# Counting the picked tokens in bf16, with gates made later, both rank parities in one operation, and expert 0's tokens signalled alone

## The chip, the cores and the metric

The kernel runs on one core of a Trainium2 chip. The metric is the device time of one execution in microseconds (us). Times are medians of several runs, and one further execution was taken with the hardware profiler.

## The reference

The input is x of 4 x 512 tokens with 128 features. It goes through a mixture-of-experts stage, a scan stage, and the same mixture-of-experts stage again:

```python
x = x + 0.5 * ffn(layernorm(x))      # stage k = 0
x = x + scan(layernorm(x))
x = x + 0.5 * ffn(layernorm(x))      # stage k = 1

# ffn: the experts choose their tokens
xn = x_flat * rsqrt(mean(x_flat**2) + EPS) * norm_weight
probs = softmax(xn @ router_w.T + router_b)
gates, idx = top_k(probs.T, cap)          # 8 experts, cap = 256 of 2048 tokens
xe = xn[idx]
hmid = gelu(einsum('ech,efh->ecf', xe, fc1_w) + fc1_b)     # 128 -> 512
ye = einsum('ecf,ehf->ech', hmid, fc2_w) + fc2_b           # 512 -> 128
out = zeros.at[idx].add(ye * gates); gate_sums = zeros.at[idx].add(gates)
out = out / maximum(gate_sums, 1e-9)
```

The scan stage does nine steps of a sine and cosine layer on shifted copies of the sequence, then a product and a projection. The change doesn't touch it.

## The kernel before

The code is written by hand, engine by engine. Each engine has its own program with explicit semaphores, and nothing is reordered. The order of the work is the order of the code, and a wait holds back all that stands behind it on its engine.

**A mixture-of-experts stage** runs twice, as k = 0 and k = 1, with all engines in the same order:

1. VectorE (DVE) makes the inverse roots and the softmax. TensorE (PE) transposes the widened probabilities into four PSUM banks, `quad`.
2. DVE and ScalarE (ACT) search each expert's 256th largest probability bit by bit, in 7 rounds (`DIGITS`). In a round both count tokens above 16 candidates, and PE adds up with the matrix `same_bf`, in bf16 (L1145).
3. The picks, all on DVE with four sums by PE in between. The layout is (expert, tile) on 128 partitions and a tile's 128 tokens along the row. DVE counts at the last three candidates (`low_cnt`, L838), PE sums them (L1148), DVE fixes the threshold and marks tokens `above` and `equal` (L848, L850) with their counts in `tile_cnt`. PE sums the counts (L1151, L1152) while DVE scans `equal_rank` (L853). DVE then marks `picked` (L861), makes `gates_t` (L864) and scans `rank` (L865), while PE sums the picks of the tiles before (L1155) into `first_slot`. DVE writes the ranks for odd and for even experts (`ranks_bf`, two operations of L870) and the one-hot `owner` of each slot (L874). The matrices of the four sums are f32 constants in `cf`, and so are the counts.
4. Slots to tokens: 16 small matmuls (L1172) gather the ranks of each slot. DVE counts them for six experts in groups of two experts (one `token_f` copy L882, four `before` operations L884, one `token_i` L893 with a signal on `token`), and ACT does the last two experts.
5. GpSimd (POOL) gathers the chosen rows from DRAM by 16 indirect DMAs, two per expert (L522, function `gather`), and waits ahead of each expert for the signal `token`. Then come 16 indirect scatters with addition into two accumulators in DRAM (L534, function `scatter`); each expert's pair waits for that expert's outputs (`y`) and for earlier scatters into the same accumulator.
6. Beside that PE transposes the rows (`take`, L1183), multiplies (`fc1` L1192, `fc2` L1206), ACT does the gelu and DVE adds the bias and multiplies by the gate (`output`, L915 and L919). Ahead of `take(0)` PE waits once for all signals on `token`.
7. The SyncE queue (SP) reads the accumulators back once the scatters have landed, and PE adds them to x with the inverse gate sums on diagonals (`add_acc`, L1229).

`chain.mark` counts an operation of DVE on its own semaphore, `chain.wait` waits for all so far, and `link` is both. `keep_warm` (L1095) issues matmuls whose result nobody uses.

Of the kernel before, what the change touches and what calls it, by code (L numbers as in the profile page):

```python
# [21 lines left out]
P = 128  # L22
TOKENS = BATCHES * SEQ
TILES = TOKENS // P
# [4 lines left out]
CT = CAP // P  # L29
# [12 lines left out]
LOW = 3  # L42
# [73 lines left out]
def build(nc, x, x_t, attn_w, attn_b, freq_w, freq_b, out_w, out_b, proj_w, proj_b, proj_wt, identity,  # L116
          router_wt, router_b, blob, fc2_b, const_f, const_i, out):
    ctx = ExitStack()
    with ctx:
        def sb(name, shape, dt=F32):  # L120
            return ctx.enter_context(nc.sbuf_tensor(name, shape, dt))
# [53 lines left out]
        low_reached = sb("low_reached", [P, LOW, P], BF16)  # L175
        low_cnt = sb("low_cnt", [P, LOW])
        low_ok = sb("low_ok", [P, LOW])
# [10 lines left out]
        ranks_bf = sb("ranks_bf", [P, 2, P], BF16)  # L188
        tile_cnt = sb("tile_cnt", [P, 3])
        allowed = sb("allowed", [P, 1])  # L190
# [3 lines left out]
        gates_t = sb("gates_t", [P, P])  # L194
        same_bf = sb("same_bf", [P, P], BF16)
        before = sb("before", [P, EXPERTS * CT, P], BF16)
        token_in = sb("token_in", [P, EXPERTS * CT])
# [281 lines left out]
        def _(pool):  # L479
# [37 lines left out]
            def gather(f, k, e):  # L517

                pool.wait_ge(f["token"], e // 2 + 1)
                for c in range(CT):  # L520
                    n = e * CT + c
                    nc.gpsimd.indirect_dma_start(  # L522
                        out=taken[:, e, c, :], out_offset=None, in_=rows_dram[k],
                        in_offset=bass.IndirectOffsetOnAxis(ap=token_i[:, n:n + 1], axis=0))\
                      .then_inc(s_taken[e], 16)
# [176 lines left out]
        def _(dve):  # L702
# [88 lines left out]
            def ffn_dve(k):  # L791
# [71 lines left out]
                dve.wait_ge(f["pcnt"], k + 1)  # L863
                nc.vector.tensor_tensor(gates_t[:, :], prob_t[:, :], picked[:, :], ALU.mult).then_inc(f["gates"], 1)  # L864
                link(nc.vector.tensor_tensor_scan(rank[:, :], picked[:, :], picked[:, :], 0.0, ALU.add, ALU.bypass))  # L865
                dve.wait_ge(f["pcnt_ps"], k + 1)
                first_slot = bank[1][:, 16:17]

                for par in range(2):
                    nc.vector.tensor_scalar(ranks_bf[:, par, 0:P - 1], rank[:, 0:P - 1], first_slot,  # L870
                                            const("parity")[:, par:par + 1], ALU.add, ALU.mult)
                link(nc.vector.tensor_tensor(picked_end[:, :], first_slot, tile_cnt[:, 2:3], ALU.add))
                link(nc.vector.tensor_scalar(own[:, :], const("slot"), picked_end[:, :], None, ALU.is_lt))
                nc.vector.scalar_tensor_tensor(owner[:, :], const("slot"), first_slot, own[:, :],  # L874
                                               ALU.is_ge, ALU.mult).then_inc(f["owner"], 1)

                for n in range(4):
                    cols = slice(4 * n, 4 * n + 4)
                    if n < 3:
                        dve.wait_ge(f["rank_ps"], n + 1)  # L880
                        ranks = quad[:, n, :].rearrange("p (m t) -> p m t", t=P)
                        chain.mark(nc.vector.tensor_copy(token_f[:, cols], ranks[:, :, P - 1]))  # L882
                        for m in range(2 * CT):
                            chain.mark(nc.vector.tensor_scalar(  # L884
                                before[:, 4 * n + m, 0:P - 1], ranks[:, m, 0:P - 1],
# [3 lines left out]
                    else:  # L889
                        dve.wait_ge(f["token_act"], k + 1)  # L890
                        link(nc.vector.tensor_scalar(token_in[:, cols], token_in[:, cols], 0.5, (P - 1) / 2,
                                                     ALU.mult, ALU.add))
                    nc.vector.scalar_tensor_tensor(token_i[:, cols], token_in[:, cols], float(TILES),  # L893
                                                   token_f[:, cols], ALU.mult, ALU.add).then_inc(f["token"], 1)

# [51 lines left out]
            dve.wait_ge(s_const, 16 * 3)  # L947
            nc.vector.tensor_copy(ranks_bf[:, :, P - 1], const("base"))
            nc.vector.tensor_scalar(same_bf[:, :], const("same"), const("later"), None, ALU.mult).then_inc(s_setup, 1)
            ffn_dve(0)  # L950


# [132 lines left out]
        def _(pe):  # L1085
# [13 lines left out]
            def ffn_pe(k):  # L1099
# [43 lines left out]
                for d in range(DIGITS):  # L1143
# [3 lines left out]
                pe.wait_ge(f["low"], LOW)  # L1147
                nc.tensor.matmul(bank[1][:, 24:24 + LOW], const("same"), low_cnt[:, :], start=True, stop=True)\  # L1148
                    .then_inc(f["low_ps"], 1)
                pe.wait_ge(f["cnt"], k + 1)  # L1150
                nc.tensor.matmul(bank[1][:, 8:9], const("same"), tile_cnt[:, 0:1], start=True, stop=True)  # L1151
                nc.tensor.matmul(bank[1][:, 9:10], const("below"), tile_cnt[:, 1:2], start=True, stop=True)\  # L1152
                    .then_inc(f["cnt_ps"], 1)
                pe.wait_ge(f["pcnt"], k + 1)
                nc.tensor.matmul(bank[1][:, 16:17], const("below"), tile_cnt[:, 2:3], start=True, stop=True)\  # L1155
                    .then_inc(f["pcnt_ps"], 1)
                if k == 0:
# [4 lines left out]
                    nc.tensor.matmul(bank[3][:, 48:48 + EXPERTS], mean_of[:, :], lin_rb[:, :], start=True, stop=True)  # L1162
                pe.wait_ge(f["gates"], k + 1)
                nc.tensor.matmul(bank[3][:, 0:TILES], gates_t[:, :], const("tile_of"), start=True, stop=True)\
                    .then_inc(f["gsum_ps"], 1)

                pe.wait_ge(f["owner"], k + 1)
                for e in range(EXPERTS):
# [6 lines left out]
                    if e % 2:  # L1175
                        ins.then_inc(f["rank_ps"], 1)

                def take(e):
# [33 lines left out]

                pe.wait_ge(f["token"], 4)
                take(0)
# [218 lines left out]
```

## Time and profile before

| | us |
|---|---|
| median of 3 runs | 335.78 |
| lowest and highest | 334.62, 336.43 |
| the profiled execution, its own time | 337.08 |
| its span, first to last instruction | 335.3 |

| engine | busy us | share |
|---|---|---|
| PE, matmuls | 254.2 | 76% |
| VectorE | 196.3 | 59% |
| ScalarE | 161.4 | 48% |
| GpSimd | 116.5 | 35% |

The page cuts the span into 40 slices of 8.4 us. In its line of PE's granted clock, 9 or more means the full 2.4 GHz and 5 means 1.2 GHz:

```profile
PE   7870043999919999999999999999820318999365
DVE  3749874233402846888888888888878761342001
POOL 2299706778860000000000000000095047788800
PEclk9696555899975999999999999999985557999969
```

Stage k = 0 fills the first 13 slices or so, the scan stage the next 14, and stage k = 1 the rest. In both stages of experts the digits of PE fall to 0 while DVE's stay at 4 to 8, and then POOL's stay at 7 or 8 for long. That is the search and the picks, and then the gathers and scatters.

### The profile page before, as it was taken

What the parts mean: (1) busy time and instruction counts of PE and PEld (TensorE: products, weight loads), DVE (VectorE), ACT (ScalarE), POOL (GpSimd) and SP (SyncE); (2) the same over time, 40 slices, a digit from 0 to 9 for tenths busy, and PEclk for the clock granted to TensorE, in tenths of its full rate; (3) what the DMA queues carried; (4) which work ended last, traced back from release to release, by engine and by line L of the source; (5) the groups of instructions that cost most, each with busy time, mean ns of one, the idle gap of its engine ahead of it and who ended that gap; (6) DMA issues with size and microseconds to landing.
All of it is one profiled execution on the core that took longest, in us unless ns stands there. A gap on an engine that the chain in (4) does not pass through costs nothing.

```text
span 335.3 us, 5813 instructions
## 1 busy us (share of the span) xinstructions
PE 254.2 (76%) x1956; PEld 188.9 (56%) x1956; DVE 196.3 (59%) x692; ACT 161.4 (48%) x378; POOL 116.5 (35%) x125
## 2 busy tenths in 40 slices
PE   7870043999919999999999999999820318999365
PEld 3640042899708766666666666667420206999164
DVE  3749874233402846888888888888878761342001
ACT  1036411774300586777777777781356034833000
POOL 2299706778860000000000000000095047788800
PEclk9696555899975999999999999999985557999969
DMA  6894951223456000000000000000002012223476
GB/s 186 216 413 187 353 210 44 59 54 36 38 93 191 0 2 1 2 2 0 2 2 0 2 2 2 0 2 2 1 25 109 0 26 54 56 46 35 37 198 189
DMA packets 15080, 24.12 MB, mean 72 GB/s; under 512 B 3024, under 2 KB 9040, under 8 KB 14544
## 3 DMA queue, kind: packets, MB, share of 16 engines
q1 hardware_dynamic: 9744, 15.26, 14.0%
q0 software_dynamic: 5312, 8.52, 11.7%
q8 instruction: 16, 0.26, 0.3%
q14 instruction: 8, 0.07, 0.1%
HBM read 14.21 MB, written 9.57 MB: 71 GB/s over the span
## 4 chain that ended last, share of the span: by engine, by line
PE 51%; DVE 17%; POOL 11%; DMA 9%; issue 7%; ACT 2%; SPq 1%; POOLq 1%; DVEq 0%
POOL acc L534 9%; PE quad L1264 6%; PE bank L1336 6%; PE quad L1319 6%; PE pair L1319 6%; DVE compared L802 5%; PE quad L1267 5%; PE quad L1192 4%; PE pair L1206 3%; PE quad L1229 3%; DMA acc<-y_gated,token_i 3%; PE bank L1095 3%; DMA acc_sb<-acc 3%; DMA tok_t<-in_x_t 2%; DMA taken<-rows,token_i 2%
## 5 line engine op out<-in xcount | busy, mean ns | idle before, releaser
L496 POOL COPY prob_wide<-normed 128x512 f32<-128x512 f32 x2 | 1.3, 662 | 145.1 <-DVE normed L778 145.1
L534 POOL DMA_INDIRECT acc<-y_gated,token_i x32 | 45.2, 1412 | 9.7 <-issue 9.1
L522 POOL DMA_INDIRECT taken<-rows,token_i x32 | 30.6, 955 | 35.4 <-DVE token_i L893 26.2
L611 ACT ACTIVATE hidden<-quad,weights 128x256 f32<-128x256 f32 x64 | 26.1, 470 | 33.8 <-PE quad L1192 33.5
L1192 PE MATMUL quad<-taken_t,weights 128*128 128x256 f32 x128 | 34.1, 414 | 1.4 <-DVE taken_t L907 1.2
L1229 PE MATMUL quad<-acc_sb,diag 128*128 128x128 f32 x128 | 21.0, 335 | 17.1 <-DMA acc_sb<-acc 17.1
L1206 PEld LDWEIGHTS pair<-weights,hidden 128*128 128x128 f32 x256 | 30.8, 192 | 0.7
L1229 PEld LDWEIGHTS quad<-acc_sb,diag 128*128 128x128 f32 x128 | 19.8, 244 | 19.6 <-issue 16.9
L1206 PE MATMUL pair<-weights,hidden 128*128 128x128 f32 x256 | 30.8, 275 | 0.0
L1192 PEld LDWEIGHTS quad<-taken_t,weights 128*128 128x128 f32 x128 | 25.4, 210 | 5.9 <-DVE taken_t L907 2.6
L915 DVE TENSOR_TENSOR y_sum<-pair,fc_bias 128x256 f32<-128x256 f32 x16 | 6.8, 425 | 36.8 <-PE pair L1206 36.8
L630 ACT ACTIVATE phase<-quad,freq_col 128x256 f32<-128x256 f32 x36 | 17.0, 473 | 18.2 <-PE quad L1267 18.2
L510 POOL TENSOR_SCALAR normed<-xres,mv,newton 128x128 f32<-128x128 f32 x32 | 24.9, 785 | 0.0
L1336 PE MATMUL bank<-cf,q_tok 128*128 128x128 f32 x144 | 23.6, 286 | 0.4 <-DVE gated L1051 0.4
L1264 PE MATMUL quad<-q,freq_sb 128*64 128x256 f32 x144 | 23.5, 404 | 0.0
L999 DVE SCALAR_TENSOR_TENSOR frac<-turns,phase 128x256 f32<-128x256 f32 x36 | 15.3, 426 | 11.9 <-ACT turns L633 11.4
L1267 PE MATMUL quad<-q,freq_sb 128*64 128x256 f32 x144 | 21.7, 379 | 0.0
L1095 PE MATMUL bank<-ones 128*128 128x512 bf16 x70 | 20.7, 461 | 1.1 <-POOL ones L482 1.1
L1319 PEld LDWEIGHTS pair<-out_w_sb,waves 64*128 64x128 f32 x288 | 17.5, 187 | 7.1 <-ACT waves L679 7.1
L1319 PEld LDWEIGHTS quad<-out_w_sb,waves 64*128 64x128 f32 x288 | 17.5, 187 | 6.6 <-ACT waves L679 6.2
L1319 PE MATMUL quad<-out_w_sb,waves 64*128 64x128 f32 x288 | 20.9, 285 | 0.0
L1319 PE MATMUL pair<-out_w_sb,waves 64*128 64x128 f32 x288 | 20.9, 285 | 0.0
(205 smaller groups left out, 484.0 us busy)
## 6 DMA issues: line engine op xcount, KB each, us to landing
weights<-in_blob SPq DMA_DIRECT2D x8, 514.0 KB, 8.8
acc<-acc_sb POOLq DMA_DIRECT2D x4, 1024.0 KB, 9.6
acc_sb<-acc SPq DMA_DIRECT2D x16, 256.0 KB, 4.0
rows<-normed SPq DMA_DIRECT2D x4, 544.0 KB, 2.9
xres<-in_x SPq DMA_DIRECT2D x4, 256.0 KB, 5.0
tok_t<-in_x_t SPq DMA_DIRECT2D x4, 256.0 KB, 6.3
out<-xres SPq DMA_DIRECT2D x4, 256.0 KB, 2.7
fc_bias<-in_fc_b SPq DMA_DIRECT2D x1, 512.0 KB, 5.7
```

Source lines behind the costliest of these rows:

```text
L510: ins = nc.gpsimd.tensor_scalar(normed[:, g, 0:C], xres[:, g, :], mv[:, g, 0:1], newton[:, 1, g:g + 1], ALU.subtract, ALU.mult)
L522: nc.gpsimd.indirect_dma_start(out=taken[:, e, c, :], out_offset=None, in_=rows_dram[k], in_offset=bass.IndirectOffsetOnAxis(ap=token_i[:, ...
L534: nc.gpsimd.indirect_dma_start(out=acc_dram[k][e % 2], out_offset=bass.IndirectOffsetOnAxis(ap=token_i[:, n:n + 1], axis=0), in_=y_gated[: ...
L611: ins = nc.scalar.activation(hidden[:, e % 2, ft, :], quad[:, 2 * (e % 2) + half, t * CAP:(t + 1) * CAP], ACT.Gelu, bias=weights[:, e, FF ...
L1095: nc.tensor.matmul(bank[1], ones3[:, :], ones3[:, :].rearrange("p (a m) -> p a m", a=1).to_broadcast([P, TPB, P]), start=True, stop=True)
L1192: ins = nc.tensor.matmul(quad[:, 2 * (e % 2) + ft // 2, (ft % 2) * CAP:(ft % 2 + 1) * CAP], weights[:, e, ft * P:(ft + 1) * P], taken_t[:, ...
L1206: ins = nc.tensor.matmul(bank[2 + e % 2][:, c * P:(c + 1) * P], hidden[:, e % 2, ft, c * P:(c + 1) * P], weights[:, e, FF + ft * C:FF + (f ...
L1229: ins = nc.tensor.matmul(quad[:, b, t * C:(t + 1) * C], diag[:, g, :], acc_sb[:, par, g, :], start=False, stop=par == 1 and t == TPB - 1, ...
L1264: nc.tensor.matmul(quad[half * NF:(half + 1) * NF, b % 2, 0:HALF], freq_sb[:, 1, :], q[:, b, PAD + half * HALF:PAD + (half + 1) * HALF], s ...
L1267: ins = nc.tensor.matmul(quad[half * NF:(half + 1) * NF, b % 2, 0:HALF], freq_sb[:, 0, :], q[:, b, PAD + half * HALF - shift:PAD + (half + ...
L1319: nc.tensor.matmul(z_ps[:, half, t * P:(t + 1) * P], waves[rows, b % 2, wave, t * P:(t + 1) * P], out_w_sb[rows, wave, :], start=t == 0 an ...
L1336: ins = nc.tensor.transpose(bank[b % 2][:, t * P:(t + 1) * P], q_tok[:, b % 2, t, :], ident)
```

## The change

It has four parts, the same for both k.

- **Counts in bf16.** `low_cnt` and `tile_cnt` become bf16. The matrices `same` and `below` get bf16 copies in a new tile `sum_bf`, made once at the start by two casts on DVE. The four sums of PE are then matmuls of bf16 by bf16.
- **Gates later.** DVE makes `gates_t` behind `owner`, and PE makes its product with `tile_of` behind the 16 rank matmuls.
- **Ranks in one operation.** One `scalar_tensor_tensor` over 2 x 127 columns takes the place of two `tensor_scalar` over 127, with `rank` and `parity` read by broadcast.
- **Expert 0 alone.** The first group of two experts gives two signals: one after the counts of expert 0, one after those of expert 1. There are five signals on `token`. POOL waits for 1, 2, 3, 3, 4, 4, 5, 5 of them ahead of its eight experts, and PE waits for 5.

```diff
-        low_cnt = sb("low_cnt", [P, LOW])
+        low_cnt = sb("low_cnt", [P, LOW], BF16)
...
-        tile_cnt = sb("tile_cnt", [P, 3])
+        tile_cnt = sb("tile_cnt", [P, 3], BF16)
...
+        sum_bf = sb("sum_bf", [P, 2, P], BF16)
...
-                pool.wait_ge(f["token"], e // 2 + 1)
+                pool.wait_ge(f["token"], e + 1 if e < 2 else e // 2 + 2)
...
                 dve.wait_ge(f["pcnt"], k + 1)
-                nc.vector.tensor_tensor(gates_t[:, :], prob_t[:, :], picked[:, :], ALU.mult).then_inc(f["gates"], 1)
                 link(nc.vector.tensor_tensor_scan(rank[:, :], picked[:, :], picked[:, :], 0.0, ALU.add, ALU.bypass))
                 dve.wait_ge(f["pcnt_ps"], k + 1)
                 first_slot = bank[1][:, 16:17]
 
-                for par in range(2):
-                    nc.vector.tensor_scalar(ranks_bf[:, par, 0:P - 1], rank[:, 0:P - 1], first_slot,
-                                            const("parity")[:, par:par + 1], ALU.add, ALU.mult)
+                nc.vector.scalar_tensor_tensor(
+                    ranks_bf[:, :, 0:P - 1],
+                    rank[:, 0:P - 1].rearrange("p (a t) -> p a t", a=1).to_broadcast([P, 2, P - 1]), first_slot,
+                    const("parity").rearrange("p (e a) -> p e a", a=1).to_broadcast([P, 2, P - 1]), ALU.add, ALU.mult)
...
+                nc.vector.tensor_tensor(gates_t[:, :], prob_t[:, :], picked[:, :], ALU.mult).then_inc(f["gates"], 1)
+
+                def tokens(cols):
+                    nc.vector.scalar_tensor_tensor(token_i[:, cols], token_in[:, cols], float(TILES),
+                                                   token_f[:, cols], ALU.mult, ALU.add).then_inc(f["token"], 1)
...
                         for m in range(2 * CT):
+                            if n == 0 and m == CT:
+                                chain.wait()
+                                tokens(slice(0, CT))
...
-                    nc.vector.scalar_tensor_tensor(token_i[:, cols], token_in[:, cols], float(TILES),
-                                                   token_f[:, cols], ALU.mult, ALU.add).then_inc(f["token"], 1)
+                    tokens(slice(CT, 2 * CT) if n == 0 else cols)
...
+            nc.vector.tensor_copy(sum_bf[:, 0, :], const("same"))
+            nc.vector.tensor_copy(sum_bf[:, 1, :], const("below"))
...
-                nc.tensor.matmul(bank[1][:, 24:24 + LOW], const("same"), low_cnt[:, :], start=True, stop=True)\
+                nc.tensor.matmul(bank[1][:, 24:24 + LOW], sum_bf[:, 0, :], low_cnt[:, :], start=True, stop=True)\
...
-                pe.wait_ge(f["token"], 4)
+                pe.wait_ge(f["token"], 5)
```

The sums of L1151, L1152 and L1155 are changed as that of L1148 is.

On DVE, from the mark of the picked tokens to the first tokens of slots, the program before has these rows (the tile names are those above; a row's line is that of its own kernel):

```order
L861 SCALAR_TENSOR_TENSOR picked,tile_cnt<-picked_eq,above 128x128
L864 TENSOR_TENSOR gates_t<-prob_t,picked 128x128
L865 SCALAR_TENSOR_TENSOR rank<-picked 128x128
L870 TENSOR_SCALAR ranks_bf<-rank,bank,cf 128x127 x2
L872 TENSOR_TENSOR picked_end<-bank,tile_cnt 128x1
L873 TENSOR_SCALAR own<-cf,picked_end 128x256
L874 SCALAR_TENSOR_TENSOR owner<-cf,bank,own 128x256
L882 COPY token_f<-quad 128x4
L884 TENSOR_SCALAR before,token_in<-quad,cf 128x127 x4
L893 SCALAR_TENSOR_TENSOR token_i<-token_in,token_f 128x4
```

and the changed program has these at the same place:

```order
L862 SCALAR_TENSOR_TENSOR picked,tile_cnt<-picked_eq,above 128x128
L865 SCALAR_TENSOR_TENSOR rank<-picked 128x128
L869 SCALAR_TENSOR_TENSOR ranks_bf<-rank,bank,cf 128x2x127
L873 TENSOR_TENSOR picked_end<-bank,tile_cnt 128x1
L874 TENSOR_SCALAR own<-cf,picked_end 128x256
L875 SCALAR_TENSOR_TENSOR owner<-cf,bank,own 128x256
L877 TENSOR_TENSOR gates_t<-prob_t,picked 128x128
L888 COPY token_f<-quad 128x4
L893 TENSOR_SCALAR before,token_in<-quad,cf 128x127 x2
L880 SCALAR_TENSOR_TENSOR token_i<-token_in,token_f 128x2
L893 TENSOR_SCALAR before,token_in<-quad,cf 128x127 x2
L880 SCALAR_TENSOR_TENSOR token_i<-token_in,token_f 128x2
```

`gates_t` has gone from between `picked` and `rank` to behind `owner`, and a `token_i` of two columns stands in the middle of the four `before`.

On PE, from the sums of the picks to the first gathered rows, the program before of k = 0 has:

```order
L1148 MATMUL bank<-low_cnt,cf 128x3
L1151 MATMUL bank<-tile_cnt,cf 128x1
L1152 MATMUL bank<-tile_cnt,cf 128x1
L1155 MATMUL bank<-tile_cnt,cf 128x1
L1160 MATMUL pair<-router_c,proj_wt_sb 128x8
L1162 MATMUL pair<-lin_rb,mean_of 128x8
L1164 MATMUL pair<-cf,gates_t 128x16
L1172 MATMUL quad<-ranks_bf,owner 128x128 x16
```

and the changed program:

```order
L1158 MATMUL bank<-low_cnt,sum_bf 128x3
L1161 MATMUL bank<-tile_cnt,sum_bf 128x1
L1162 MATMUL bank<-tile_cnt,sum_bf 128x1
L1165 MATMUL bank<-tile_cnt,sum_bf 128x1
L1170 MATMUL pair<-router_c,proj_wt_sb 128x8
L1172 MATMUL pair<-lin_rb,mean_of 128x8
L1178 MATMUL quad<-ranks_bf,owner 128x128 x16
L1185 MATMUL pair<-cf,gates_t 128x16
```

The four sums take their matrix from `sum_bf`, and the product with `gates_t` now stands behind the rank matmuls.

## Rows read from the trace of the kernel before

**Rows 1.** The page, part 4: shares of the chain that ended last, by engine.

```profile
PE 51%; DVE 17%; POOL 11%; DMA 9%; issue 7%; ACT 2%; SPq 1%; POOLq 1%; DVEq 0%
```

**Rows 2.** Timeline of POOL: start us, duration us, instruction, idle before it and its releaser.

```profile
51.09 1.08 POOL L522 DMA_INDIRECT taken<-rows,token_i  x1 [10.58 <-DVE token_i L893]
...
73.85 0.97 POOL L534 DMA_INDIRECT acc<-y_gated,token_i  x1 [0.30 <-DVE y_gated L919]
...
87.60 1.55 POOL L534 DMA_INDIRECT acc<-y_gated,token_i  x1 [0.30 <-issue]
...
96.86 1.55 POOL L534 DMA_INDIRECT acc<-y_gated,token_i  x1 [0.30 <-issue]
...
271.92 1.06 POOL L522 DMA_INDIRECT taken<-rows,token_i  x1 [15.64 <-DVE token_i L893]
...
317.68 1.55 POOL L534 DMA_INDIRECT acc<-y_gated,token_i  x1 [0.30 <-issue]
```

**Rows 3.** Timeline of DVE from 64 to 100 us: the outputs of expert 5.

```profile
84.44 0.61 DVE L919 TENSOR_SCALAR y_gated<-y_sum,taken 128x128 f32<-128x128 f32 x2
```

**Rows 4.** Timeline of all engines from 39 to 51 us: the picks of k = 0.

```profile
39.78 0.19 PE L1145 MATMUL bank<-enough,same_bf 128*128 128x1 bf16 x1 [2.98 <-DVE enough L808]
...
40.07 0.16 DVE L829 CAST digit<-bank 128x1 int32<-128x1 f32 x1 [0.28 <-PE bank L1145]
...
41.70 0.59 PE L1148 MATMUL bank<-low_cnt,cf 128*128 128x3 f32 x2 [1.73 <-DVE low_reached L838]
42.32 0.16 DVE L842 TENSOR_SCALAR_CACHE_REDUCE low_ok<-bank 128x3 f32<-128x3 f32 x1 [0.68 <-PE bank L1148]
...
43.56 0.43 DVE L853 TENSOR_TENSOR_SCAN equal_rank<-equal 128x128 f32<-128x128 f32 x1
...
44.70 0.16 DVE L857 TENSOR_SCALAR allowed<-bank 128x1 f32<-128x1 f32 x1 [0.71 <-PE bank L1152]
...
45.80 0.29 DVE L864 TENSOR_TENSOR gates_t<-prob_t,picked 128x128 f32<-128x128 f32 x1
...
46.01 0.42 DVE L865 TENSOR_TENSOR_SCAN rank<-picked 128x128 f32<-128x128 f32 x1
...
46.52 0.61 DVE L870 TENSOR_SCALAR ranks_bf<-rank,bank,cf 128x127 bf16<-128x127 f32 x2
...
47.62 0.49 DVE L874 SCALAR_TENSOR_TENSOR owner<-cf,bank,own 128x256 bf16<-128x256 f32 x1
...
48.80 0.16 DVE L882 COPY token_f<-quad 128x4 f32<-128x4 f32 x1 [0.70 <-PE quad L1172]
48.88 0.34 DVE L884 TENSOR_SCALAR_CACHE_REDUCE before<-quad,cf 128x127 bf16<-128x127 f32 x1
...
49.15 0.35 DVE L884 TENSOR_SCALAR_CACHE_REDUCE before<-quad,cf 128x127 bf16<-128x127 f32 x1
...
50.08 0.16 DVE L893 SCALAR_TENSOR_TENSOR token_i<-token_in,token_f 128x4 int32<-128x4 f32 x1
```

**Rows 5.** The same timeline from 53 to 56 us: last tokens, first gathered rows.

```profile
53.05 0.16 DVE L893 SCALAR_TENSOR_TENSOR token_i<-token_in,token_f 128x4 int32<-128x4 f32 x1
...
55.16 0.66 PE L1183 MATMUL bank<-cf,taken 128*128 128x128 f32 x2 [6.35 <-DMA taken<-rows,token_i]
```

**Rows 6.** Timeline of DVE from 13 to 15 us: the setup ahead of the softmax.

```profile
13.32 0.28 DVE L949 TENSOR_SCALAR same_bf<-cf 128x128 bf16<-128x128 f32 x1
14.52 0.29 DVE L759 TENSOR_TENSOR logits<-pair,newton 128x128 f32<-128x128 f32 x1 [0.92 <-PE pair L1106]
```

**Rows 7.** Chain that ended last, in order of time: start us, us, what.

```profile
104.46 3.86 PE quad L1229 x16
...
328.88 2.96 PE quad L1229 x24
```

**Rows 8.** Windows: stretch, length; busy us of PE, PEld, DVE, ACT, POOL; PEclk, DMA share, GB/s.

```profile
98.00:110.70 12.70, 10.00 (x42) 8.30 (x43) 3.39 (x21) 1.19 (x2) 0.41 (x1) 0.54 0.58 168
110.70:131.50 20.80, 20.55 (x141) 14.16 (x139) 12.69 (x56) 14.43 (x30) 0.00 (x0) 1.00 0.00 1
```

More of the change, by code:

```diff
@@ L1147, in ffn_pe @@
                 pe.wait_ge(f["low"], LOW)
-                nc.tensor.matmul(bank[1][:, 24:24 + LOW], const("same"), low_cnt[:, :], start=True, stop=True)\
+                nc.tensor.matmul(bank[1][:, 24:24 + LOW], sum_bf[:, 0, :], low_cnt[:, :], start=True, stop=True)\
                     .then_inc(f["low_ps"], 1)
                 pe.wait_ge(f["cnt"], k + 1)
-                nc.tensor.matmul(bank[1][:, 8:9], const("same"), tile_cnt[:, 0:1], start=True, stop=True)
-                nc.tensor.matmul(bank[1][:, 9:10], const("below"), tile_cnt[:, 1:2], start=True, stop=True)\
+                nc.tensor.matmul(bank[1][:, 8:9], sum_bf[:, 0, :], tile_cnt[:, 0:1], start=True, stop=True)
+                nc.tensor.matmul(bank[1][:, 9:10], sum_bf[:, 1, :], tile_cnt[:, 1:2], start=True, stop=True)\
                     .then_inc(f["cnt_ps"], 1)
                 pe.wait_ge(f["pcnt"], k + 1)
-                nc.tensor.matmul(bank[1][:, 16:17], const("below"), tile_cnt[:, 2:3], start=True, stop=True)\
+                nc.tensor.matmul(bank[1][:, 16:17], sum_bf[:, 1, :], tile_cnt[:, 2:3], start=True, stop=True)\
                     .then_inc(f["pcnt_ps"], 1)
@@ L1162, in ffn_pe @@
                     nc.tensor.matmul(bank[3][:, 48:48 + EXPERTS], mean_of[:, :], lin_rb[:, :], start=True, stop=True)
-                pe.wait_ge(f["gates"], k + 1)
-                nc.tensor.matmul(bank[3][:, 0:TILES], gates_t[:, :], const("tile_of"), start=True, stop=True)\
-                    .then_inc(f["gsum_ps"], 1)
                 pe.wait_ge(f["owner"], k + 1)
@@ L1176, in ffn_pe @@
                         ins.then_inc(f["rank_ps"], 1)
+                pe.wait_ge(f["gates"], k + 1)
+                nc.tensor.matmul(bank[3][:, 0:TILES], gates_t[:, :], const("tile_of"), start=True, stop=True)\
+                    .then_inc(f["gsum_ps"], 1)
                 def take(e):
```

## The prediction

> **What bounds the kernel now.** I read the chain that ended last first. By engine it gives PE half of the span and POOL a ninth [rows 1], so it seems to say that PE sets the end of an expert stage too. At POOL's scatter of expert 1 at 73.85 it leaves POOL and follows DVE's outputs back into PE. So the second view is POOL's timeline [rows 2]. In k = 0 POOL starts its first gather at 51.09 and its last scatter at 96.86. Those are 32 instructions, 16 gathers and 16 scatters, with 0.30 us between any two, also at 73.85, where a releaser is named. 0.30 is what stands before every other one as well, so nothing was waited for there. The 32 instructions of k = 1, from 271.92 to 317.68, have the same gaps. POOL, not PE, is the bound from the first gather to the last scatter.
>
> How much room PE's side has is read from the outputs. POOL's pair for an expert waits for that expert's outputs. The tightest is expert 5 in k = 0: its outputs end at 84.44 + 0.61 = 85.05 [rows 3], and its pair starts at 87.60 [rows 2]: 2.55 us of room.
>
> What releases POOL in the first place is DVE's first `token_i`, named in both first-gather rows after 10.58 and 15.64 us of idle POOL. Ahead of it stands the serial chain of the picks, DVE with short sums of PE in between [rows 4]. I expect any microsecond taken out of this chain to move the first gather, then all 32 instructions of POOL, and then everything behind the stage, since stage k = 1 depends on the scan and the scan on stage k = 0. That is why a chain on engines with much idle time is worth looking at.
>
> **The change part by part.** All figures are for k = 0; those of k = 1 differ by at most a few hundredths, so each term counts twice.
>
> *Sum of the low counts.* In f32 the matmul is two passes, 0.59 long, and DVE goes on 0.62 after its start (41.70 to 42.32). In bf16 the nearest case is the digit sum just ahead: 128 x 128 by one column, 0.19 long, and DVE goes on 0.29 after its start (39.78 to 40.07). Three columns instead of one change nothing I can see. Gain 0.62 - 0.29 = 0.33.
>
> *Sums of above and equal.* Here DVE has its own work while PE sums: the scan from 43.56 for 0.43, to 43.99. Two f32 matmuls made DVE wait until 44.70. Two in bf16 would be done by about 43.56 + 0.29 + 0.10 = 43.95, an estimate (start beside the scan, one bf16 sum with its hand-over, a tenth for the second). So the scan is late next, by a hair. Between the end of a scan and the next operation behind both waits lies 0.09 (46.01 + 0.42 = 46.43, next at 46.52). DVE goes on at 44.08. Gain 44.70 - 44.08 = 0.62; what PE saves beyond it only empties PE. If the second sum cost as much as the first (0.19 more), DVE would go on near 44.15: gain 0.55.
>
> *Gates later.* The scan of `rank` takes the place of `gates_t` at 45.80, runs 0.43, and DVE goes on at 46.32 instead of 46.52. PE's sum in bf16 would be handed over near 45.80 + 0.29 = 46.09, hidden by the scan. Gain 0.20. The 0.29 of `gates_t` reappear behind `owner`, where DVE idles 0.70 for the rank matmuls (row of 48.80). That cover stays, so it costs nothing; without it the price would be about 0.21. On PE the product with `gates_t` is passed by the rank matmuls, and DVE wants it only behind its last `token_i` at 53.05 [rows 5].
>
> *Ranks in one.* Two operations take 0.61. The nearest row for one `scalar_tensor_tensor` of 254 columns with a scalar in PSUM and a bf16 result is `owner`, 256 columns: 0.49. Gain 0.12. Bounds: 0.35, the row of one pass over 127 columns (49.15), if the second half came free, a gain of 0.26; and two such passes without overlap, 0.70, a loss of 0.09. I take the row of the same operation and length.
>
> *Expert 0 alone.* The `before` operations start 0.27 apart (48.88, 49.15). Signalling after two instead of four starts the first `token_i` 2 x 0.27 = 0.54 earlier. It has 2 columns instead of 4; its length doesn't change (0.16 is the floor of these rows). The extra wait and the extra `token_i` push everything behind them on DVE back by some 0.20: expert 1's tokens, six more groups and the gate sums. Who waits for that? POOL's third gather comes two instructions behind its first, 2 x (1.08 + 0.30) = 2.8 us, and by then expert 1's tokens, some 0.7 behind expert 0's, are long there. PE's wait for all five signals: the last `token_i` ends at 53.21 now, and would end at 53.21 - 1.27 + 0.20 = 52.14. The first gathered rows reach PE at 55.16 - 1.81 = 53.35. Room 1.2 us, so the added wait is covered. Gain 0.54.
>
> *Setup.* Two casts of 128 x 128 to bf16, each at most the 0.28 of `same_bf`, 0.56 in all. DVE then idles 0.92 for PE's logits [rows 6]. Cost nothing; 0.56 if that cover were gone.
>
> Sum: 0.33 + 0.62 + 0.20 + 0.12 + 0.54 = 1.81 per stage, 3.62 in both. On the road to the first rows the gather's own 0.8 us between `token_i` and POOL's start stays as it is.
>
> Does anything take it back behind POOL's start? PE's side shifts with the gathered rows, so its 2.55 of room stays, except for TensorE's clock. Work at 1.2 GHz costs double: 16 matmuls of L1229 take 3.86 us in k = 0, 0.241 each, and 24 take 2.96 in k = 1, 0.123 each, at 2.4 GHz [rows 7]. At the hand-over to the scan, from 98.00 to 110.70, the granted clock is 0.54 on average [rows 8], so when it rises there is worth a microsecond or two, before and after the change alike. The three runs of before span 1.8 us, about that much. The Trainium skill, "TensorE: Matmul & The Clock Gate", section "What's actually happening", says that the monitor of PE's activity runs free and isn't reset by the kernel's start. By that rule a rise doesn't move with the work that is 1.8 us earlier, and the head start wins or loses a part at random; the spread of the runs agrees, and the sum's middle stays.
>
> One rule speaks against the change. With the earlier start one more gather falls beside DVE's `before` operations. The first gather, beside a busy DVE, takes 1.08, and the scatter at 73.85 takes 0.97 [rows 2], so I bound the price by the 0.11 between them. The Trainium skill, "SBUF — State Buffer", section "Who interferes with whom", says that DVE operations with two SBUF inputs or in a two-port mode share a port pair with GpSimd, while those with an accumulator output do not; by it the `before` operations cost POOL nothing. Either way the sum stands.
>
> Against the profiled execution, span 335.3 plus 1.78 around it, the sum gives 337.08 - 3.62 = 333.46. That execution lies 1.30 above the median of the runs. I take the same difference from the median: 335.78 - 3.62 = **332.2 us**.
>
> **The rivals.**
>
> *The small terms fall short.* The combined rank operation gains nothing, the sums of above and equal gain 0.55, and POOL loses 0.11: 0.12 + 0.07 + 0.11 = 0.30 per stage. That gives 332.2 + 0.6 = 332.8. For it: no broadcast operation of just this form is in these rows. Against: `owner` is the same operation and length.
>
> *Part of it doesn't reach POOL.* If POOL's start hung on something other than the first `token_i` (the wait for the DRAM rows, say), the 0.54 of the early signal would be lost: 335.78 - 2 x 1.27 = 333.2. Against it: both first-gather rows name `token_i` after over 10 us of idleness. This is also the case in which the change doesn't do what it says.
>
> *The clock rises later at a hand-over.* If behind one of the two rows of scatters 16 more matmuls of L1229 run at 1.2 GHz, that costs 16 x 0.118 = 1.9: 334.1. For it: from 104.46 the path is PE's [rows 7], and the granted clock is near its lower level. Against: it may as well rise earlier, 330.3, and with 0.54 in the row there is little left to lose in k = 0. Inside the gathers a rise later by as much eats 1.9 of the 2.55 of room, and POOL doesn't notice.
>
> *Slower: the scan begins at the lower clock.* From 110.70 to 131.50 PE is busy 20.55 of 20.80 us at clock 1.00 [rows 8]. If the earlier hand-over left the clock at 1.2 GHz there, each microsecond of that work would take two. Past 3.62 us of work so lost the kernel is slower than before, past 5.3 it is so by over 0.5%. Half the stretch would give 332.2 + 10 = 342. For it: the eight `keep_warm` matmuls are all that bridges PE's pause. Against: PE is busy without a gap there, and the pause before it has the same length after the change.
>
> **How the numbers follow.** The forecast, 331.3 to 333.0 with the scatter of three-run medians: 0.60. Small terms short, 332.8: 0.12. Early signal lost, 333.2: 0.06. Clock worse, around 334.1: 0.11; better, around 330.3: 0.08. Slower: 0.03. The range 331.0 to 334.0 leaves out the better clock, the slower case and half of the worse clock, 0.16. 0.5%, about what a measurement of this kernel can tell from no change, is 1.7 us, so faster means under 334.1. All but half of the worse clock and the slower case are there: faster 0.91, same 0.06, slower 0.03.
>
> **What would show it.** In the changed profile: the sum of the low counts 0.2 long and DVE on after 0.3; `allowed` following the `equal_rank` scan by 0.09 and its idle time gone; `rank` directly behind `picked`; one `ranks_bf` of 0.49; the first `token_i` two `before` operations behind the rank matmuls, and 1.8 us sooner counted from the last digit; POOL without a gap over 0.3 between its first gather and last scatter. From L829 of the last digit to POOL's first gather it is 51.09 - 40.07 = 11.02 us now; 9.2 would be right. A gap in POOL's row of scatters, PE's first `take` released by `token` instead of the rows, or a clock of 0.5 inside the scan would show me wrong.

## The result, and the profile after

| | before | changed |
|---|---|---|
| median, us | 335.6 (6 runs) | 332.06 (6 runs) |
| lowest and highest | 334.62, 337.09 | 331.28, 332.97 |
| profiled execution, its own time | 337.08 | 332.97 |
| its span | 335.3 | 330.8 |

The changed kernel takes 0.9888 of the time before, with a 95% interval of 0.986 to 0.9917. The forecast was 332.2.

The timeline of all engines from 40 to 56 us of the changed kernel has the picks of k = 0, to be laid beside [rows 4, 5]:

```profile
41.06 0.16 DVE L830 CAST digit<-bank 128x1 int32<-128x1 f32 x1 [0.28 <-PE bank L1155]
...
42.66 0.19 PE L1158 MATMUL bank<-low_cnt,sum_bf 128*128 128x3 bf16 x1 [1.70 <-DVE low_reached L839]
42.88 0.16 DVE L843 TENSOR_SCALAR_CACHE_REDUCE low_ok<-bank 128x3 f32<-128x3 f32 x1 [0.28 <-PE bank L1158]
...
44.13 0.42 DVE L854 TENSOR_TENSOR_SCAN equal_rank<-equal 128x128 f32<-128x128 f32 x1
...
44.20 0.17 PE L1162 MATMUL bank<-tile_cnt,sum_bf 128*128 128x1 bf16 x1
44.59 0.16 DVE L858 TENSOR_SCALAR allowed<-bank 128x1 f32<-128x1 f32 x1
...
45.69 0.42 DVE L865 TENSOR_TENSOR_SCAN rank<-picked 128x128 f32<-128x128 f32 x1
...
46.15 0.49 DVE L869 SCALAR_TENSOR_TENSOR ranks_bf<-rank,bank,cf 128x254 bf16<-128x254 f32 x1
...
47.13 0.49 DVE L875 SCALAR_TENSOR_TENSOR owner<-cf,bank,own 128x256 bf16<-128x256 f32 x1
...
47.54 0.28 DVE L877 TENSOR_TENSOR gates_t<-prob_t,picked 128x128 f32<-128x128 f32 x1
...
48.32 0.16 DVE L888 COPY token_f<-quad 128x4 f32<-128x4 f32 x1 [0.50 <-PE quad L1178]
...
49.05 0.16 DVE L880 SCALAR_TENSOR_TENSOR token_i<-token_in,token_f 128x2 int32<-128x2 f32 x1
...
52.76 0.17 DVE L880 SCALAR_TENSOR_TENSOR token_i<-token_in,token_f 128x4 int32<-128x4 f32 x1
...
54.14 0.66 PE L1193 MATMUL bank<-cf,taken 128*128 128x128 f32 x2 [5.28 <-DMA taken<-rows,token_i]
```

`allowed` no longer names a releaser: the scan is late, not PE. `gates_t` lies in DVE's wait for the rank matmuls, and `owner` to `token_f` is 1.19 as before (1.18). POOL's timeline, beside [rows 2]:

```profile
50.06 1.08 POOL L523 DMA_INDIRECT taken<-rows,token_i  x1 [8.74 <-DVE token_i L880]
...
75.40 1.61 POOL L535 DMA_INDIRECT acc<-y_gated,token_i  x1 [0.30 <-issue]
...
86.66 1.55 POOL L535 DMA_INDIRECT acc<-y_gated,token_i  x1 [0.30 <-DVE y_gated L927]
...
95.92 1.55 POOL L535 DMA_INDIRECT acc<-y_gated,token_i  x1 [0.30 <-issue]
...
267.34 1.06 POOL L523 DMA_INDIRECT taken<-rows,token_i  x1 [13.66 <-DVE token_i L880]
...
313.10 1.55 POOL L535 DMA_INDIRECT acc<-y_gated,token_i  x1 [0.30 <-issue]
```

The outputs of experts 2 and 5, from DVE's timeline, beside [rows 3]:

```profile
71.41 0.48 DVE L927 TENSOR_SCALAR y_gated<-y_sum,taken 128x128 f32<-128x128 f32 x2
...
82.60 0.48 DVE L927 TENSOR_SCALAR y_gated<-y_sum,taken 128x128 f32<-128x128 f32 x2
```

They end at 71.89 and 83.08, and POOL's scatters for them start at 75.40 and 86.66. No gap in POOL's 32 instructions of either stage is over 0.31.

From the last digit (L829 before, L830 now) to the first gather it is 9.00 us where it was 11.02 in k = 0, and 8.96 where it was 10.95 in k = 1: 2.02 and 1.99. Behind it POOL needs 45.86 and 45.76 from first gather to last scatter, before 45.77 and 45.76. The whole span cut at these points, with a second profile of each kernel from the experiments below:

| stretch, us | before | before again | changed | changed again |
|---|---|---|---|---|
| start to last digit, k = 0 | 40.07 | 40.35 | 41.06 | 40.96 |
| last digit to first gather, k = 0 | 11.02 | 11.03 | 9.00 | 9.00 |
| first gather to last scatter, k = 0 | 45.77 | 45.76 | 45.86 | 45.81 |
| last scatter to last group of L1229 (L1239) | 13.71 | 12.38 | 12.04 | 11.66 |
| from there to last digit, k = 1 | 150.40 | 150.40 | 150.42 | 150.42 |
| last digit to first gather, k = 1 | 10.95 | 10.95 | 8.96 | 8.96 |
| first gather to last scatter, k = 1 | 45.76 | 45.81 | 45.76 | 45.76 |
| last scatter to the end | 17.62 | 17.0 | 17.70 | 19.6 |

Three of the eight stretches do not move by more than 0.1, two carry the change, and three wander: the start, the hand-over behind the scatters of k = 0, and the tail. "Hand-over" is short here for the fourth stretch, in which the accumulators come back and PE adds them. The 4.5 us between the two first spans are 4.01 of picks, 1.67 of hand-over, less 0.99 at the start and 0.19 in the other stretches.

### The profile page after: what moved, and what is told of

The parts are those of the page before. It is cut to its first block, busy times and chain, and to the rows that moved or that the text cites. A ratio compares the mean times of both kernels' runs of the same rounds, so it can differ in the third digit from the quotient of the medians.

```text
span 330.8 us, 5799 instructions
## 1 busy us (share of the span) xinstructions
PE 250.1 (76%) x1948; PEld 184.3 (56%) x1948; DVE 195.1 (59%) x694; ACT 161.4 (49%) x378; POOL 116.6 (35%) x125
## 3 DMA queue, kind: packets, MB, share of 16 engines
HBM read 14.21 MB, written 9.57 MB: 72 GB/s over the span
## 4 chain that ended last, share of the span: by engine, by line
PE 57%; DVE 17%; DMA 10%; POOL 7%; issue 5%; ACT 2%; SPq 1%; POOLq 1%; DVEq 0%
PE quad L1202 8%; PE quad L1274 6%; POOL acc L535 6%; PE bank L1346 6%; PE pair L1216 6%; PE pair L1329 6%; PE quad L1329 6%; DVE compared L803 5%; PE quad L1277 5%; DMA acc_sb<-acc 3%; PE bank L1105 3%; DMA acc<-y_gated,token_i 3%; PE quad L1239 2%; DMA tok_t<-in_x_t 2%; DMA taken<-rows,token_i 2%
## 5 line engine op out<-in xcount | busy, mean ns | idle before, releaser
L1239 PE MATMUL quad<-acc_sb,diag 128*128 128x128 f32 x128 | 19.5, 318 | 18.5 <-DMA acc_sb<-acc 18.5
L1239 PEld LDWEIGHTS quad<-acc_sb,diag 128*128 128x128 f32 x128 | 18.3, 228 | 21.1 <-issue 18.1
L1009 DVE SCALAR_TENSOR_TENSOR frac<-turns,phase 128x256 f32<-128x256 f32 x36 | 15.3, 425 | 11.9 <-ACT turns L634 11.4
L803 DVE TENSOR_SCALAR_CACHE_REDUCE compared<-quad,cand 128x1024 bf16<-128x1024 f32 x14 | 18.0, 1284 | 6.0 <-PE quad L1143 5.5
```

The lines of the kernel that those rows point to most:

```text
L803: link(nc.vector.tensor_scalar(compared[:, :], quad[:, :, :].rearrange("p a b -> p (a b)")[:, 0:own_tiles * P], cand[:, :].bitcast(F32), N ...
L1239: ins = nc.tensor.matmul(quad[:, b, t * C:(t + 1) * C], diag[:, g, :], acc_sb[:, par, g, :], start=False, stop=par == 1 and t == TPB - 1, ...
```

## The experiments

All are timed against the kernel before in alternating rounds. Of each profile I use the stretches of the table. Where medians differ by less than 1 us between two variants, their intervals overlap, and the verdict rests on the rows.

**The f32 sums put back.**

```diff
-        low_cnt = sb("low_cnt", [P, LOW], BF16)
+        low_cnt = sb("low_cnt", [P, LOW])
...
-        tile_cnt = sb("tile_cnt", [P, 3], BF16)
+        tile_cnt = sb("tile_cnt", [P, 3])
...
-                nc.tensor.matmul(bank[1][:, 24:24 + LOW], sum_bf[:, 0, :], low_cnt[:, :], start=True, stop=True)\
+                nc.tensor.matmul(bank[1][:, 24:24 + LOW], const("same"), low_cnt[:, :], start=True, stop=True)\
```

and the other three sums likewise.

> The changed kernel with its four small sums back in f32 (matrices, low_cnt and tile_cnt in f32). Nothing is left out of the computation. Theory (POOL is the bound from the first gather to the last scatter, so every microsecond of the picks passes through): per stage it loses 0.40 at low_ok, 0.68 at allowed and some 0.17 at ranks_bf, 1.25 in all. From the last digit (L830) to POOL's first gather 9.00 becomes about 10.25, POOL's 32 instructions have no gap over 0.31, and the time is 332.06 + 2.5 = 334.6. Rival (PE's side sets the pace inside the stage, and the change's gain came mostly from where the clock rises): the picks grow as said, but the time stays within 1 of 332.1.

Measured: 334.04 (8 runs), ratio 0.9932 (0.9906 to 0.9957). Last digit to first gather is 10.37 and 10.30, so the f32 sums cost 1.37 and 1.34 per stage, a little over the 1.25 expected, and POOL's stretches are 45.82 and 45.77. The difference of the two ratios, 0.0044, is 1.5 us, and that of the medians 2.0, less than the 2.7 of the rows but inside what the two intervals allow. The rival, a time within 1 of 332.1, is out. The timeline of this kernel shows what the third sum does:

```profile
46.34 0.42 DVE L865 TENSOR_TENSOR_SCAN rank<-picked 128x128 f32<-128x128 f32 x1
46.36 0.58 PE L1165 MATMUL bank<-tile_cnt,cf 128*128 128x1 f32 x2 [1.24 <-DVE picked L862]
...
47.06 0.49 DVE L869 SCALAR_TENSOR_TENSOR ranks_bf<-rank,bank,cf 128x254 bf16<-128x254 f32 x1 [0.30 <-PE bank L1165]
```

With `gates_t` gone, DVE waits 0.30 for the f32 sum. From the scan to `ranks_bf` it is 0.72. In the kernel before it is also 0.72 from `gates_t` to `ranks_bf` (45.80 to 46.52, [rows 4]). So with f32 sums the place of the gates makes no difference to DVE: they filled the wait for PE.

**The early signal taken back.**

```diff
-                pool.wait_ge(f["token"], e + 1 if e < 2 else e // 2 + 2)
+                pool.wait_ge(f["token"], e // 2 + 1)
...
-                            if n == 0 and m == CT:
-                                chain.wait()
-                                tokens(slice(0, CT))
...
-                    tokens(slice(CT, 2 * CT) if n == 0 else cols)
+                    tokens(cols)
...
-                pe.wait_ge(f["token"], 5)
+                pe.wait_ge(f["token"], 4)
```

> The changed kernel with the two experts of the first group signalled together again (four signals, POOL and PE wait as before). Theory: the first gather starts 0.55 later after the rank matmuls, expert 1's tokens and all later ones come 0.19 sooner, nobody gains from that; time 332.06 + 1.1 = 333.2. Rival (the rows reach PE no sooner by an earlier signal, since POOL's descriptor work or the wait for five signals takes it back): no more than 0.3 slower, 332.1 to 332.4, and PE's first take moves by less than 0.3 against the last digit.

Measured: 332.93 (6 runs), ratio 0.9895 (0.9858 to 0.9931). `token_f` to `token_i` is 1.28 instead of 0.73, and last digit to first gather 9.57 and 9.50 instead of 9.00 and 8.96. POOL's stretches are 45.84 and 45.77. The 0.55 passes through in full in the rows.

**Gates and ranks as before.** `gates_t` and PE's product with it go back to their places, and `ranks_bf` is two operations again:

```diff
-                nc.vector.scalar_tensor_tensor(
-                    ranks_bf[:, :, 0:P - 1],
...
+                for par in range(2):
+                    nc.vector.tensor_scalar(ranks_bf[:, par, 0:P - 1], rank[:, 0:P - 1], first_slot,
+                                            const("parity")[:, par:par + 1], ALU.add, ALU.mult)
```

> The changed kernel with gates_t back between picked and rank (on PE its product ahead of the rank matmuls) and the ranks again in two operations. Theory: 0.26 for the gates (0.21 of the operation and 0.05 that the hand-over of the sum hid or not) and 0.12 for the ranks, 0.35 to 0.38 per stage: from the last digit to the first gather 9.37 instead of 9.00, time 332.06 + 0.7 = 332.8. Rival (gates_t behind owner isn't hidden, and delays token_f or the rank matmuls): then undoing it costs less than 0.2 per stage, and owner to token_f is shorter here than in the changed kernel's 1.19.

Measured: 332.77 (10 runs), ratio 0.9904 (0.9872 to 0.9935). Last digit to first gather is 9.35 and 9.27: 0.21 for the gates (`allowed` to the `rank` scan 1.31 instead of 1.10) and 0.12 for the ranks. `owner` to `token_f` stays 1.19. The rival, gates that are not hidden, is out: it wanted less than 0.2 per stage and a shorter `owner` to `token_f`.

The three parts taken out singly cost 1.37 + 0.57 + 0.35 = 2.29 in k = 0, where all together bring 2.02. The 0.27 too much is counted twice: it is the wait for the f32 sum that opens only when the gates are moved, 0.30 in the row above.

**Is POOL the bound, and how much room has PE's side?** Extra copies on ScalarE delay the outputs and leave the picks as they are (last digit to first gather 9.03 and 8.96 with four, 9.00 and 8.96 with eight). They stand in the first expert of both stages, four in one kernel, eight in the other, and their source `spin` is filled once in the setup:

```diff
                         act.wait_ge(f["hid_ps"], 2 * e + half + 1)
+                        if e == 0 and half == 0:
+                            for _ in range(4):
+                                chain.link(nc.scalar.activation(signs[:, :], spin[:, :], ACT.Copy))
```

> The changed kernel with four extra copies of 128x1024 on ScalarE (about 1.15 us each with its link, result unused) ahead of the first gelu of expert 0, in both stages; a small setup copy fills their source. By the changed kernel's rows the hidden features of expert 0 wait 1.75 us for PE anyway, so the outputs of all experts come about 4.6 - 1.75 = 2.9 us later. Theory (POOL is the bound, and the outputs have 3.5 us of room): no gap over 0.35 in POOL's 32 instructions, first gather to last scatter still 45.8, the time the same within 0.7. Rival (the chain of waits is right and PE with DVE's outputs sets when POOL scatters): POOL's stretch grows by 2.9 per stage, time 338.

> The same with eight copies, 9.2 us, outputs later by about 7.4. Theory: the room of 3.5 is used up and the rest shows: first a gap before the scatters of expert 0, about 1.6, then more, 3.9 in all at expert 2; POOL's stretch 49.7 instead of 45.8, time 340; more if PE's pause lets the clock fall. Rival (PE sets the pace already): 7.4 per stage, time 347.

Measured: four copies 333.55 (8 runs), ratio 0.9927 (0.9895 to 0.996); eight copies 344.85 (2 runs), ratio 1.0268 (1.0174 to 1.0362). With four, POOL's stretches are 46.29 and 46.24, only 0.5 longer, while expert 2's outputs come 3.2 later against the first gather (25.04 instead of 21.83 us behind it). In k = 1 they come 2.6 later. The rival asked for 338 and for 2.9 per stage, so POOL is the bound. My own expectation missed too: it had no gap over 0.35 and a time within 0.7 of 332.06. The median is 1.5 longer; the rows account for 0.9 of that. POOL does wait once in each stage, here in the timeline of k = 0 with four copies:

```profile
73.22 0.97 POOL L536 DMA_INDIRECT acc<-y_gated,token_i  x1 [0.30 <-issue]
74.98 1.61 POOL L536 DMA_INDIRECT acc<-y_gated,token_i  x1 [0.79 <-DVE y_gated L933]
```

and DVE's outputs of expert 2 there:

```profile
73.59 0.63 DVE L933 TENSOR_SCALAR y_gated<-y_sum,taken 128x128 f32<-128x128 f32 x2
```

They end at 74.22. POOL could have started at 73.22 + 0.97 + 0.30 = 74.49, after them, and starts at 74.98, 0.76 behind them. So here a signal had to come 0.76 ahead of POOL's start, or POOL paid the rest. Expert 2's room in the changed kernel is not 75.40 - 71.89 = 3.51 but 3.51 - 0.76 = 2.75, and 3.21 - 2.75 = 0.46 is about what POOL's stretch grew by in k = 0 (0.43). In k = 1 the room is smaller, 2.83 - 0.76 = 2.07, the outputs come 2.56 later, and the stretch grew by 0.48. With eight copies:

```profile
68.35 0.94 POOL L524 DMA_INDIRECT taken<-rows,token_i  x1 [0.31 <-issue]
73.14 1.01 POOL L536 DMA_INDIRECT acc<-y_gated,token_i  x1 [3.85 <-DVE y_gated L933]
```

POOL stands idle for 3.85, then for 1.39 and 1.50 more, and its stretches are 51.68 and 52.70, 5.8 and 6.9 longer. I had expected 3.9 and a time of 340, the rival 7.4 and 347; the 344.85 lie between the two. The outputs of expert 2 come 8.5 and 8.9 later instead of 7.4. The rows show two things that add to the delay, and no run separates them. The table load for gelu, 1.28 long and at 50.08 in the changed kernel, where ScalarE had nothing else to do, stands behind the copies at 65.66 (with four copies it does too, at 61.03). And the clock fell in PE's pause, at 67.5 in k = 0 and 289.4 in k = 1. Less the room of 2.75 and 2.07, the delays of 8.5 and 8.9 leave 5.8 and 6.8, which is what POOL's stretches grew by. So past the room PE's side is the bound and adds its delay in full.

**The clock at the hand-overs.** Matmuls without use bridge PE's pause ahead of the adding of the accumulators, first 24 in both stages:

```diff
+                keep_warm(24)
                 pe.wait_ge(f["diag"], k + 1)
                 add_acc(0, 0)
```

> The changed kernel with 24 more matmuls whose result nobody uses (keep_warm) on PE behind the last expert, ahead of the wait for the accumulators, in both stages. They take 5.2 us at 2.4 GHz and end before the accumulators come back, 7 us after PE fell idle. Theory (the granted clock at the two hand-overs is worth one to two microseconds and differs from run to run, since a rise keeps no fixed distance to the work): the clock is at 2.4 GHz through the adding of the accumulators in k = 0, the spread between the runs shrinks, and the time falls by 0.5 to 1.5, to 331.0. Rival (the hand-over waits for the DMA of the accumulators whatever the clock): the same as the changed kernel within 0.3, and if the extra matmuls run at 1.2 GHz (10 us) they delay the adding and cost up to 3.

Measured: 333.63 (7 runs), ratio 0.9911 (0.9876 to 0.9947). My expectation failed. In PE's timeline:

```profile
89.71 5.34 PE L1105 MATMUL bank<-ones 128*128 128x512 bf16 x24
98.46 3.59 PE L1239 MATMUL quad<-acc_sb,diag 128*128 128x128 f32 x16 [3.40 <-DMA acc_sb<-acc]
...
106.26 3.73 PE L1239 MATMUL quad<-acc_sb,diag 128*128 128x128 f32 x32
```

The bridge ended 3.4 us too soon, the clock fell at 98.3, just ahead of the adding, and the 16 matmuls took 3.59. These rows count records: an f32 matmul of the program shows as two, so 16 of them are eight matmuls, here and in the rows of the kernel before. In k = 1 the clock fell at 320.2, in the middle of the adding, and the tail was 18.9, between the 17.7 and 19.6 of the changed kernel's two profiles. The spread between the runs, 331.74 to 334.66, did not shrink either. Yet the hand-over of k = 0 is short, 11.18 against 12.04 and 11.66, and the profiled execution took 332.11. So no row shows what makes the median 1.5 longer than the changed kernel's, and this stays open. A bridge that fills the pause to its end is tried below.

**A smaller split, and a full bridge.** The first group gives one signal per gather of expert 0:

```diff
-                pool.wait_ge(f["token"], e + 1 if e < 2 else e // 2 + 2)
                 for c in range(CT):
+                    pool.wait_ge(f["token"], c + 1 if e == 0 else 3 if e == 1 else e // 2 + 3)
...
-                            if n == 0 and m == CT:
+                            if n == 0 and m in (1, CT):
                                 chain.wait()
-                                tokens(slice(0, CT))
+                                tokens(slice(m - 1, m))
```

> The changed kernel with the split carried one step further: the first group gives three signals, one per gather of expert 0 and one for expert 1, and POOL waits ahead of each gather (1, 2, 3, 3, then 4, 4, 4, 4 and so on, PE waits for 6). Theory (POOL is the bound and hangs on the first token_i): token_f to token_i shrinks from 0.73 by one before operation, 0.27, to 0.46; last digit to first gather 8.73 instead of 9.00; the second gather, over 1.3 later, never waits; time 332.06 - 0.54 = 331.5. Rival (the second gather now waits for its own token, or POOL's start is limited by something else): a gap between POOL's first two gathers over 0.5, and nothing gained.

Measured: 331.61 (6 runs), ratio 0.9856 (0.9822 to 0.9889). `token_f` to `token_i` is 0.46, last digit to first gather 8.75 and 8.69, and POOL's second gather follows with 0.30:

```profile
48.98 1.09 POOL L523 DMA_INDIRECT taken<-rows,token_i  x1 [8.32 <-DVE token_i L880]
...
50.37 0.99 POOL L523 DMA_INDIRECT taken<-rows,token_i  x1 [0.30 <-issue]
```

The other kernel adds 36 bridging matmuls in k = 0 alone:

```diff
+                if k == 0:
+                    keep_warm(36)
                 pe.wait_ge(f["diag"], k + 1)
                 add_acc(0, 0)
```

> The kernel of g_each_gather with 36 matmuls whose result nobody uses on PE behind the last expert of k = 0 alone, ahead of the wait for the accumulators. 24 of them ended 3.4 us before the accumulators came and the clock fell all the same; 36 take 7.8 us and end within a microsecond of that. Theory (work at 1.2 GHz at the first hand-over costs 1 to 2 us): the clock stays at 2.4 GHz there, the first 16 matmuls of L1239 take 2.0 instead of 3.7, from POOL's last scatter to the last group of the adding it is 11 instead of 12.0 us, and the time is 331.5 - 1.0 = 330.5. Rival (these matmuls wait for the accumulators' DMA whatever the clock): 11.9 to 12.0 between the two, and 331.5.

Measured: 331.4 (6 runs), ratio 0.9863 (0.9826 to 0.99). PE's timeline:

```profile
91.28 7.93 PE L1105 MATMUL bank<-ones 128*128 128x512 bf16 x36
99.04 1.95 PE L1239 MATMUL quad<-acc_sb,diag 128*128 128x128 f32 x16
102.81 2.17 PE L1239 MATMUL quad<-acc_sb,diag 128*128 128x128 f32 x16 [1.82 <-DMA acc_sb<-acc]
...
106.55 3.73 PE L1239 MATMUL quad<-acc_sb,diag 128*128 128x128 f32 x32
```

The clock does not fall, and the first 16 take 1.95. From the last scatter (95.30) to the last group it is 11.25, against 11.98 in the kernel without the bridge: 0.7, not the 1.0 expected, as PE then waits 1.82 for the accumulators' DMA. That these 0.7 are the clock's is not shown: the kernel with 24 matmuls has 11.18 with its first 16 at the lower clock. In both kernels with a bridge the last eight records ahead of `keep_warm(8)` follow without a wait, while in the changed kernel they wait 0.57 for the DMA:

```profile
105.24 1.16 PE L1239 MATMUL quad<-acc_sb,diag 128*128 128x128 f32 x8 [0.57 <-DMA acc_sb<-acc]
```

The expected 330.5 was not reached, and in the medians nothing of the bridge can be seen.

The changed kernel itself ran beside these two:

> The changed kernel itself, on the same chip as the two above, since they differ from it by less than two separate sets of runs do. Both theories: 331.5 to 332.6; it says how much of a difference of 0.5 is only the chip or the hour.

Measured: 332.15 (6 runs), ratio 0.9871 (0.9832 to 0.9909). The finer split is ahead of it by 0.5 in the medians, as its rows say, but the intervals overlap.

**The kernel before, a second profile.**

> The kernel before, profiled a second time. The changed kernels' profiles agree within 0.1 in every stretch but three: the start to the last digit (40.1 to 41.1), the hand-over from POOL's last scatter to the last group of the adding (11.7 to 12.1), and the tail behind the last scatter (16.7 to 19.6). The first profile of the kernel before has 40.07, 13.7 and 17.6. Theory (the 1.7 more in its hand-over is where the clock happened to rise, not the change): the picks again 11.0 and 10.95, POOL's stretches 45.8, and a hand-over that differs from 13.7, most likely near 12. Rival (the earlier picks shorten the hand-over too, since they shift it against something fixed): 13.7 again.

Measured: 335.55 (8 runs), ratio 1.0004 (0.9966 to 1.0041). The picks are 11.03 and 10.95 again, POOL's stretches 45.76 and 45.81. The hand-over is 12.38 instead of 13.71. PE's timeline in the first profile of the kernel before:

```profile
104.46 3.86 PE L1229 MATMUL quad<-acc_sb,diag 128*128 128x128 f32 x16 [0.61 <-DMA acc_sb<-acc]
...
108.11 2.62 PE L1095 MATMUL bank<-ones 128*128 128x512 bf16 x8
110.57 3.73 PE L1229 MATMUL quad<-acc_sb,diag 128*128 128x128 f32 x32
```

and in the second:

```profile
104.78 3.17 PE L1229 MATMUL quad<-acc_sb,diag 128*128 128x128 f32 x16 [0.30 <-DMA acc_sb<-acc]
107.79 1.89 PE L1095 MATMUL bank<-ones 128*128 128x512 bf16 x8
109.52 3.73 PE L1229 MATMUL quad<-acc_sb,diag 128*128 128x128 f32 x32
```

The same eight bridging matmuls take 2.62 in one and 1.89 in the other. The first 16 records differ by 0.69 in the same way. So the 1.33 between the two hand-overs is where the clock rose (109.6 and 106.3, 12.7 and 9.2 behind the last scatter), and it arises without the change. The remaining 0.3 to 0.7 to the changed kernel's 12.04 and 11.66 is about what the profiles of the variants without a bridge show among themselves (11.66 to 12.4), so I don't assign it. Both values of the kernel before lie at the top of that span or above it, and in the changed kernel the clock rose 6.8 behind the last scatter in both profiles. Two profiles of the kernel before can't rule out that the change has a small share there.

## Why the prediction was right

The time lies 0.1 from the forecast, and the mechanism is shown: each part changes the picks by its own amount, and POOL's 32 instructions pass it on. That the total is so close is partly luck, since the rows give 4.01 where the sum said 3.62, and the medians 3.5 in the first set of runs and 4.4 in the later one (336.57 to 332.15).

- **Sum of the low counts**, predicted 0.33, measured 0.43 in the stretch from last digit to `low_ok` (2.25 to 1.82; in k = 1 0.41). The matmul is 0.19 long as taken from the digit sum. The hand-over was mis-sized: DVE goes on 0.22 behind the matmul's start, not 0.29. The digit sum was the wrong neighbour for that.
- **Sums of above and equal**, predicted 0.62, measured 0.68 (1.14 to 0.46 from scan to `allowed`). The scan is next, as said. The miss is the 0.09 behind it, read from the `rank` scan of the kernel before. That figure had a wait for PE in it; behind a scan alone it is 0.04.
- **Gates later**, predicted 0.20, measured 0.26 from the operation behind `picked` to `ranks_bf` (0.72 to 0.46), of which 0.21 is the operation and 0.05 the same misread figure. It came free on both engines. What the prediction did not see is that this gain exists only together with the bf16 sum.
- **Ranks in one**, predicted 0.12, measured 0.12. The operation is 0.49 long, as the `owner` row said; reading by broadcast costs nothing.
- **Expert 0 alone**, predicted 0.54, measured 0.55. The extra 0.2 on DVE is there (counted from the last digit the first `token_i` comes 2.02 sooner, 7.99 instead of 10.01, the last only 1.28, 11.70 instead of 12.98), and nobody waits: PE's first `take` is released by the rows, at 54.14.
- **Setup**, predicted to cost nothing. DVE still idles 0.86 for PE ahead of the logits, behind the two casts. The starts of the changed kernel's variants span 40.1 to 41.1, the two of before 40.07 and 40.35. In the profile shown the logits begin at 15.32 instead of 14.52, since PE's matmuls for them waited for the input's DMA until 11.63 instead of 10.82: that is 0.8 of the 0.99 at the start. From the logits to the last digit it is 25.74 instead of 25.55; there the clock rose at 20.8 instead of 17.4. That the casts cost nothing is read from DVE's idle time; no run isolates it.
- **The price of one more gather beside DVE's work**, bounded by 0.11: POOL's first three gathers take 1.08, 0.98 and 0.94 in both kernels. There is none. The Trainium skill, "SBUF — State Buffer", section "Who interferes with whom", exempts the `tensor_scalar` form that also writes its accumulator, as the `before` operations do, from the modes that take the port pair shared with GpSimd. These rows agree.
- **Room on PE's side**, given as 2.55. This was wrong by 0.76, since POOL needs a signal that much ahead. The sentence that POOL wouldn't notice outputs 1.9 later was therefore too sure: it would have noticed 0.1. Nor does the room stay as it was. For expert 5 it is 86.66 - 83.08 = 3.58 in k = 0 of the changed kernel and 2.61 in its k = 1; in k = 0 the clock rose 8.3 behind the first gather there, and 10.7 behind it in the kernel before.
- **The clock.** That the place of a rise is worth a microsecond or more at a hand-over is shown by the 1.33 between the two profiles of the kernel before. Where the clock rises behind the last scatter of k = 1 differs too: 6.9 and 8.1 us behind it before, with tails of 17.62 and 17.0, and 8.1 and 11.9 in the changed kernel, with tails of 17.70 and 19.6. The slower case, a scan that begins at 1.2 GHz, did not come: the clock rose at 102.7, ahead of the scan, and the stretch with the scan in it is 150.42 as before (150.40).

## What to carry to other kernels

Check which engine's instructions follow each other without a gap before believing a chain of waits: here the chain gave POOL 11% of the span, and POOL set 91.5 us of it, 27%. A chain of tiny operations on idle engines that releases such an engine is worth every tenth of a microsecond, and splitting its first result off brought 0.55 per stage for 0.2 of work that nobody waited for. Cut the span at landmarks and compare stretches; where runs wander by a microsecond or more, only that tells terms of 0.1 to 0.7 apart.

## What was not expected of the hardware

- POOL starts an indirect DMA 0.76 to 0.85 us behind the end of the operation whose signal it waited for (0.76 in the kernel with four copies; 49.05 + 0.16 = 49.21 to 50.06 in the changed one), but 0.30 behind its own last instruction if the signal is there in time.
- DVE goes on 0.28 us behind the end of its own operation when a bf16 sum on PE lies between (L839's end to L843), 0.68 for an f32 one of the same shape.
- In the kernel with 24 bridging matmuls PE stood idle for 3.4 us ahead of the adding, and the clock fell; with 36 and no pause ahead of the adding it held.
